# Constant-weight matmuls into an unread bank, in TensorE's waits of a hybrid block

## The chip, the cores and the metric

The kernel runs on one core of a Trainium2 chip. The metric is the device time of one execution in microseconds (us). The engines are TensorE (PE in the profile; PEld is its weight load), VectorE (DVE), ScalarE (ACT), GpSimd (POOL) and SyncE (SP), which here only starts transfers. Every engine runs its own instruction stream in order, and they meet at semaphores.

## The reference, cut to what matters

The input is 8 sequences of 256 rows of 128 numbers. Four residual layers follow each other, each behind a layer norm: a state-space layer, a mixture-of-experts feed-forward, attention with mixed heads, and the same feed-forward again.

```python
x = u                                         # (8, 256, 128), float32
x = x + ssm(layernorm(x))                     # Win and Wout divided by max(largest singular value, 1)
x = x + ffn(layernorm(x))                     # 8 experts, the best 2 of each row, and a shared expert
x = x + attention(layernorm(x))               # 16 heads of 8
x = x + ffn(layernorm(x))

def ffn(x):                                   # per row
    scores = softmax(x @ w_router.T); the two best, normed to sum 1 -> cw
    y = sum over experts of cw * ((silu(x @ wg) * (x @ wu)) @ wd)
    return y + (silu(x @ wg_s) * (x @ wu_s)) @ wd_s
```

The largest singular values of the two weights come from powers of the Gram matrix: six rounds of three squarings, with a scaling by the trace in each round.

## The kernel before, in words

All of the 2048 rows stay in SBUF. Work on them goes by four chunks of 512 rows. Most products are made in three passes (`split3`, L183 to L187): operands are split into a high part of a shorter type and a low part, and high x high, high x low, low x high add up in one PSUM bank.

**Late squarings.** `squarings(i)` (L1089) is one round on TensorE: three times a wait for `square_kept`, two 128x128 products (four instructions), and behind the first of them a wait for `trace_part` and the trace product (L1098). Rounds 2 to 5 run between DVE's, ACT's and POOL's elementwise work of the state-space layer, whose order is written by hand at L613 to L645. DVE's part of a squaring is the copy back (`keep_step`, L503), the diagonal and its sum (`trace_step`, L486 and L487) and the scaling (`scale_step`, L492 to L496). In between DVE runs `bound` (L565, the minimum, one half of the rows at a time), `difference` (L575), `sum_of_squares` (L570), `discriminant` (L580) and `norm` (L586). ACT squares what `bound` gave (L941), and POOL multiplies and adds (L335, L340). In rounds 3 and 4 half of one projection (`project(3, ...)`, L1123 to L1126) follows the squarings on TensorE. Squares lie in bank 2, traces in bank 3, that projection in banks 4 to 7.

**First turning of a feed-forward.** `feed_forward(f)` (L1140) begins, behind what is left of the layer before it (`before`, in the second one the last turning of the attention output, L1346), with `turn_chunk(0)` and `logits(0)`. `turn_chunk(0)` waits for the normed rows (DVE, L468) and transposes them into bank 7 (L1150). ACT copies the high part out (L961), DVE makes the low part (L680), ACT copies the whole (L965), and `logits(0)` (L1156) waits for that. Then `chunk(0)` sends gate and up products without a stop (L185 to L187); ACT makes Silu of the gates (L975). Behind its second Silu ACT makes the router's exponentials (L969), from which DVE makes the experts' weights (L716 to L720) and POOL spreads them (L352, L359), before POOL norms the second chunk (L311, L370). TensorE stops there until POOL has made the low part of a product (L376), and starts again with a down product (L185).

In the first feed-forward bank 4 is written next by `spread_weights` (L1160), behind the logits; in the second its last reader is the attention's accumulation (L865).

Of the kernel before, what the change touches and what calls it, by code (L numbers as in the profile page):

```python
# [69 lines left out]
def build(nc, x, w_in_out, w_ssm, w_ssm_out, ssm_cols, log_gamma, w_router, w_gate, w_up, w_down,  # L70
          w_qkv, w_pre, w_post, w_attn_out, b_attn_out, rope, ident, expert_no, out):
    with ExitStack() as ctx:
        def sb(name, shape, dt=F32):
            return ctx.enter_context(nc.sbuf_tensor(name, shape, dt))
# [20 lines left out]
        WSH, WSL = sb("WSH", [P, 4, P], F32R), sb("WSL", [P, 4, P], F32R)  # L95
# [57 lines left out]
        bank = [PS[:, n * CHUNK:(n + 1) * CHUNK] for n in range(8)]  # L153
# [70 lines left out]
        def trace_bank(i):  # L224

            return bank[5] if i == 1 else bank[3]

        def square_bank(i):

            return (bank[4] if i <= 1 else bank[2])[:, 0:2 * P].rearrange("p (m n) -> p m n", m=2)  # L230
# [844 lines left out]
        def _(pe):  # L1075
# [10 lines left out]
            last.then_inc(square_ready, 1)  # L1086
            pe.wait_ge(ones_ready, 1)

            def squarings(i):  # L1089

                for n in range(SQUARINGS):
                    pe.wait_ge(square_kept, i * SQUARINGS + n + 1)
                    for m in range(2):
                        last = nc.tensor.matmul(square_bank(i)[:, m, :], POW[:, m, :], POW[:, m, :], start=True, stop=True)
                    last.then_inc(square_ready, 1)
                    if n == 0:
                        pe.wait_ge(trace_part, i + 1)
                        nc.tensor.matmul(trace_bank(i)[:, 0:2], ones[:, :], tr2[:, 0:2], start=True,  # L1098
                                         stop=True).then_inc(trace_ready, 1)

            squarings(0)
            for c in range(CHUNKS):
                turn(NA, c, xn[c], turn_bank(c))
# [11 lines left out]
            for m in range(3):  # L1115
                project(m)
            pe.wait_ge(SA["tb"], HALVES)
            squarings(1)
            pe.wait_ge(square_kept, 2 * SQUARINGS + 1)
            pe.wait_ge(SA["tc"], HALVES)  # L1120
            for i in range(2, ROUNDS):
                squarings(i)
                if i == 3:  # L1123
                    project(3, 0, CHUNKS // 2)
                if i == 4:
                    project(3, CHUNKS // 2, CHUNKS)  # L1126
            for c in range(CHUNKS):
# [3 lines left out]
                for t in range(c * CT, (c + 1) * CT):  # L1131
                    last = nc.tensor.matmul(PS[:, t * P:(t + 1) * P], F[7][:, t * P:(t + 1) * P], WSO[:, :],
                                            start=True, stop=True)
                last.then_inc(SA["y"], 1)
                if c == 0:
                    pe.wait_ge(trace_part, ROUNDS + 1)
                    nc.tensor.matmul(trace_bank(ROUNDS)[:, 0:4], ones[:, :], tr2[:, 0:4], start=True,
                                     stop=True).then_inc(trace_ready, 1)

            def feed_forward(f, then=None, before=None):  # L1140
                N, R, G = NF[f], SR[f], SE[f]

                def turn_chunk(c):
                    pe.wait_ge(N["xn"], c + 1)
                    if c > 0:
                        pe.wait_ge(R["index"], c)
                    if c > 2:
                        pe.wait_ge(G["res"], c - 2)
                    for t in range(CT):
                        last = nc.tensor.transpose(bank[7][:, t * P:(t + 1) * P], xn[0][:, t * P:(t + 1) * P], ID[:, :])  # L1150
                    last.then_inc(N["turned"], 1)

                def logits(c):
                    pe.wait_ge(N["xt"], c + 1)
                    for t in range(CT):
                        last = nc.tensor.matmul(LOGITS[:, t, :], xT[0][:, t * P:(t + 1) * P], WR[:, :],  # L1156
                                                start=True, stop=True)
                    last.then_inc(R["logit"], 1)
# [10 lines left out]

                if before:  # L1170
                    before()
                turn_chunk(0)
                logits(0)

# [38 lines left out]
                def chunk(c):  # L1213
                    last = c == CHUNKS - 1
                    for k in range(KT):
                        n = c * KT + k
                        gate(c, k)
                        up(c, k)
                        if k == (4 if c == 0 else 2):
                            spread_weights(c)  # L1220
                        if n >= LAG:
                            down(n - LAG)
                        if k == (6 if c == 0 else 0) and not last:
                            turn_chunk(c + 1)
                        if k == (8 if c == 0 else 3) and not last:
                            logits(c + 1)
                        if k == (8 if last else 9) and c > 0:
                            if last and then:
                                pe.wait_ge(NB["xt"], 1)
                            turn_back(c - 1)  # L1230
                        if last and then:
                            then(k)
# [18 lines left out]
            pe.wait_ge(w_hi, 5)  # L1251
            pe.wait_ge(w_lo, 4)
            feed_forward(0, start_of_attention)


# [97 lines left out]
            project_out(CHUNKS - 1)  # L1353

            feed_forward(1, before=lambda: turn_out(CHUNKS - 1))


# [64 lines left out]
```

## Time and profile before

| | |
|---|---|
| median of 3 runs | 676.7 us (676.67 to 677.69) |
| the profiled execution | 678.02 us |
| its span, from the first to the last instruction | 676.2 us |
| mean granted TensorE clock | 0.937 |
| TensorE, VectorE, ScalarE, GpSimd busy | 584.8, 526.3, 449.2, 388.8 us |
| HBM traffic | 5.07 MB read, 1.05 MB written |

How to read it: the profiled execution has its own time, which need not be the median, and its span leaves out what lies ahead of the first and behind the last instruction. The granted clock is a share of TensorE's full 2.4 GHz; 0.50 is 1.2 GHz. A busy TensorE is not one at its peak, since the ends of matmuls are modelled and each has a tail that overlaps the next one. What counts for the time is the chain of waits, the work that was last at each step.

### The profile page before, as it was taken

The numbers are of one execution on the slowest core, as the hardware profiler recorded it, in microseconds if no ns is written. First come the engines' busy times: TensorE is split into PE (matmuls) and PEld (weight loads), VectorE is DVE, ScalarE is ACT, GpSimd is POOL, SyncE is SP. The second block draws the span as 40 slices with busy tenths as digits, with TensorE's granted clock in tenths as the row PEclk, the third lists the DMA queues.
The fourth block names the chain that finished last, engine by engine and source line by source line (L and its number), as shares of the span: only waits on it lengthen the run. The fifth ranks groups of instructions, "written<-read, shape, count | busy, mean of one in ns | idle before, by whom it ended". The sixth has DMA issues, their size and how long they took to land.

```text
span 676.2 us, 11782 instructions
## 1 busy us (share of the span) xinstructions
PE 584.8 (86%) x3194; PEld 501.5 (74%) x3194; DVE 526.3 (78%) x1213; ACT 449.2 (66%) x1096; POOL 388.8 (57%) x455
## 2 busy tenths in 40 slices
PE   3652636799999989899999999999999869999996
PEld 2532435577788777899999999999999547787884
DVE  4979896657758878799999989899888674685754
ACT  2373511465665554999999999999999454665653
POOL 1556171756757556765565556565654165776654
PEclk9985667899999999999999999999999898999999
DMA  8000001000000000000000000000000000000001
GB/s 266 4 0 0 1 0 32 1 0 2 0 1 1 0 1 0 2 0 0 0 0 0 0 0 0 0 0 1 0 1 1 1 0 1 0 17 0 17 1 32
DMA packets 6783, 6.49 MB, mean 10 GB/s; under 512 B 1248, under 2 KB 5600, under 8 KB 6752
## 3 DMA queue, kind: packets, MB, share of 16 engines
q1 hardware_dynamic: 6752, 6.12, 3.0%
q8 instruction: 14, 0.23, 0.1%
q14 instruction: 17, 0.14, 0.1%
HBM read 5.07 MB, written 1.05 MB: 9 GB/s over the span
## 4 chain that ended last, share of the span: by engine, by line
PE 64%; DVE 14%; POOL 10%; issue 5%; ACT 4%; DMA 1%; POOLq 0%; SPq 0%; ACTq 0%; DVEq 0%
PE PS L1302 16%; PE PS L185 12%; PE PS L186 12%; PE PS L187 12%; PE PS L1322 8%; POOL HL L376 4%; POOL FW L370 3%; DVE FW L468 2%; POOL rs L311 1%; PE PS L1156 1%; DVE DIAG L486 1%; DMA X<-x 1%; POOL cwx L359 1%; DVE stats L456 1%; ACT L969 1%
## 5 line engine op out<-in xcount | busy, mean ns | idle before, releaser
L376 POOL TENSOR_TENSOR HL<-F,HH 128x512 fp32r<-128x512 f32 x104 | 133.7, 1293 | 95.3 <-ACT HH L981 95.3
L432 POOL TENSOR_TENSOR F<-F,rz 128x256 f32<-128x256 f32 x128 | 79.0, 617 | 101.1 <-DVE rz L850 100.5
L1302 PE MATMUL PS<-F,FW 128*128 (+1 forms) x512 | 131.3, 380 | 0.1
L1052 ACT ACTIVATE F<-PS,nmax 128x256 f32<-128x256 f32 x256 | 120.6, 484 | 3.0 <-DVE nmax L859 3.0
L975 ACT ACTIVATE F<-PS 128x512 f32<-128x512 f32 x104 | 62.2, 599 | 72.7 <-PE PS L187 71.2
L735 DVE TENSOR_TENSOR F<-F,PS 128x512 f32<-128x512 f32 x88 | 60.3, 685 | 61.8 <-ACT F L975 51.3
L854 DVE TENSOR_TENSOR HL<-PS,HH 128x512 fp32r<-128x512 f32 x128 | 88.5, 691 | 22.9 <-ACT HH L1047 21.2
L185 PE MATMUL PS<-HH,VH 128*128 128x256 f32 x256 | 95.8, 374 | 0.2 <-DVE HL L854 0.2
L1302 PEld LDWEIGHTS PS<-F,FW 128*128 128x128 f32 x512 | 87.6, 190 | 7.2 <-issue 0.3
L859 DVE TENSOR_REDUCE nmax<-PS 128x2 f32<-128x512 f32 x128 | 87.1, 681 | 0.1
L739 DVE TENSOR_TENSOR F<-F,PS 128x512 f32<-128x512 f32 x104 | 71.5, 687 | 17.8 <-PE PS L187 14.2
L1047 ACT CAST HH<-PS 128x512 fp32r<-128x512 f32 x128 | 75.4, 589 | 11.1 <-PE PS L1322 1.1
L426 POOL TENSOR_TENSOR FW<-F,WPRE 128x256 f32 (+1 forms) x128 | 78.6, 615 | 3.5 <-issue 1.5
L981 ACT CAST HH<-F 128x512 fp32r<-128x512 f32 x104 | 64.0, 616 | 23.1 <-DVE F L739 23.1
L1322 PE MATMUL PS<-ID,F 128*128 128x128 f32 x512 | 77.0, 273 | 2.4 <-POOL F L432 1.7
L186 PE MATMUL PS<-HL,VH 128*128 128x256 f32 x256 | 72.1, 282 | 0.0
L187 PE MATMUL PS<-HH,VL 128*128 128x256 f32 x256 | 71.6, 280 | 0.0
L1058 ACT ACTIVATE F<-F,rz 128x256 f32<-128x256 f32 x128 | 66.3, 518 | 0.0
L865 DVE SCALAR_TENSOR_TENSOR F<-PS,WPOST,F 128x256 f32 (+1 forms) x128 | 61.5, 480 | 0.4 <-PE PS L187 0.4
L1322 PEld LDWEIGHTS PS<-ID,F 128*128 128x128 f32 x512 | 59.3, 140 | 3.2 <-POOL F L432 3.2
L185 PE MATMUL PS<-HH,WDH 128*128 128x512 f32 x104 | 44.2, 425 | 13.9 <-POOL HL L376 13.5
L1052 ACT ACTIVATION_READ_ACCUMULATOR F<-PS,nmax 128x1 f32 x256 | 54.1, 211 | 0.0
(187 smaller groups left out, 1263.0 us busy)
## 6 DMA issues: line engine op xcount, KB each, us to landing
out<-X SPq DMA_DIRECT2D x4, 256.0 KB, 2.3
FW<-w_gate SPq DMA_DIRECT2D x1, 832.0 KB, 5.5
FW<-w_up SPq DMA_DIRECT2D x1, 832.0 KB, 7.1
FW<-w_down SPq DMA_DIRECT2D x1, 832.0 KB, 9.1
FW<-rope SPq DMA_DIRECT2D x1, 512.0 KB, 3.5
WQ<-w_qkv SPq DMA_DIRECT2D x1, 320.0 KB, 5.9
WS<-w_ssm SPq DMA_DIRECT2D x1, 256.0 KB, 5.9
WN<-w_in_out SPq DMA_DIRECT2D x1, 128.0 KB, 2.1
```

Source lines behind the costliest of these rows:

```text
L185: nc.tensor.matmul(out_ap, wh, mh, start=start, stop=False)
L186: nc.tensor.matmul(out_ap, wh, ml, start=False, stop=False)
L187: return nc.tensor.matmul(out_ap, wl, mh, start=False, stop=stop)
L376: nc.gpsimd.tensor_tensor(HL[n % 5][:, :], HF[n % 4][:, :], HH[n % 5][:, :].bitcast(F32), ALU.subtract).then_inc(G["lo"], 1)
L426: nc.gpsimd.tensor_tensor(QP[k][:, :], QT[:, bass.ts(x // HEADS, T)], WPRE[:, bass.ds(x % HEADS, 1)].broadcast_to([P, T]), ALU.mult).then_ ...
L432: nc.gpsimd.tensor_tensor(PN[k][:, T:2 * T], PN[k][:, T:2 * T], rz[k][:, 1:2].broadcast_to([P, T]), ALU.mult).then_inc(SH["pn"], 1)
L854: nc.vector.tensor_tensor(PTL[k][:, :], bank[2 + k % 2][:, :], PTH[k][:, :].bitcast(F32), ALU.subtract).then_inc(SH["lo"], 1)
L859: nc.vector.tensor_reduce(nmax[k][:, :], score_bank(k)[:, :].rearrange("p (i j) -> p i j", j=T), AX.X, ALU.max, negate=True).then_inc(SH[" ...
L1047: nc.scalar.copy(PTH[k][:, :], bank[2 + k % 2][:, :]).then_inc(SH["hi"], 1)
L1052: last = nc.scalar.activation(PN[k][:, i * T:(i + 1) * T], score_bank(k)[:, i * T:(i + 1) * T], ACT.Exp, bias=nmax[k][:, i:i + 1], accum_o ...
L1302: last = nc.tensor.matmul(score_bank(k)[:, i * T:(i + 1) * T], QP[k][:, i * P:(i + 1) * P], KF[:, bass.ts(x // HEADS, T)], start=True, sto ...
L1322: last = nc.tensor.transpose(bank[2 + k % 2][:, j * T + i * P:j * T + (i + 1) * P], PN[k][:, i * T + j * P:i * T + (j + 1) * P], ID[:, :])
```

## The change

A function `spin` sends a number of matmuls, all with the same constant weights (the first 128 columns of `WSH`) and the same 512 columns of `WSH` as the moving operand, into a bank that nobody reads before it is written anew. They wait for nothing and raise no semaphore. Three stand behind each squaring of the rounds 2 to 5 (behind the trace product where there is one), eight ahead of the first turning of the first feed-forward, five ahead of that of the second (behind the last turning of the attention output), and five behind the first turning of both, ahead of the logits. That is 36 + 13 + 10 = 59.

```diff
+            def spin(to, turns):
+
+                for _ in range(turns):
+                    nc.tensor.matmul(to[:, :], WSH[:, 0, :], WSH[:, :, :].rearrange("p m n -> p (m n)"), start=True, stop=True)
+
             def squarings(i):
 
                 for n in range(SQUARINGS):
...
                         pe.wait_ge(trace_part, i + 1)
                         nc.tensor.matmul(trace_bank(i)[:, 0:2], ones[:, :], tr2[:, 0:2], start=True,
                                          stop=True).then_inc(trace_ready, 1)
+                    if i >= 2:
+                        spin(bank[0], 3)
...
                     for t in range(CT):
                         last = nc.tensor.transpose(bank[7][:, t * P:(t + 1) * P], xn[0][:, t * P:(t + 1) * P], ID[:, :])
                     last.then_inc(N["turned"], 1)
+                    if c == 0:
+                        spin(bank[4], 5)
...
                 if before:
                     before()
+                spin(bank[4], 8 if f == 0 else 5)
                 turn_chunk(0)
                 logits(0)
```

## Rows read from the trace of the kernel before

**Rows 1.** The page's first line.

```profile
span 676.2 us, 11782 instructions
```

**Rows 2.** Windows, TensorE: stretch, its length, busy (instructions), granted clock, DMA share, GB/s.

```profile
49.00:76.00 27.00, 11.96 (x38) 0.50 0.00 1
...
106.80:110.10 3.30, 0.00 (x0) 1.00 0.00 0
110.20:120.30 10.10, 8.08 (x25) 0.50 0.17 52
130.70:137.40 6.70, 4.03 (x10) 0.50 0.00 0
272.00:275.00 3.00, 1.17 (x7) 1.00 0.00 0
533.00:536.70 3.70, 1.84 (x10) 1.00 0.02 4
...
557.30:564.10 6.80, 6.10 (x17) 0.50 0.00 0
```

**Rows 3.** Chain of waits in order of time: start, us, engine and line.

```profile
56.55 1.23 PE PS L1094 x4
...
58.28 1.24 PE PS L1094 x4
...
110.16 1.10 PE PS L1150 x4
...
113.26 1.88 PE PS L1156 x8
...
119.22 0.60 ACT F L975
...
143.18 1.06 PE PS L1156 x8
144.24 0.33 PE PS L185
144.57 0.23 PE PS L186
...
535.28 0.67 PE PS L1150 x4
...
537.95 1.88 PE PS L1156 x8
...
543.85 0.60 ACT F L975
```

**Rows 4.** Timeline of TensorE at 71 and 534: start, us, line, operation.

```profile
71.16 1.22 PE L1094 MATMUL PS<-POW 128*128 128x128 f32 x4 [2.51 <-DVE POW L503]
72.03 0.77 PE L185 MATMUL PS<-XH,WSH 128*128 x1
72.61 0.63 PE L186 MATMUL PS<-XL,WSH 128*128 x1
73.03 0.63 PE L187 MATMUL PS<-XH,WSL 128*128 x1
...
534.30 0.65 PE L1346 MATMUL PS<-ID,FW 128*128 128x128 f32 x4 [0.78 <-ACT FW L1064]
```

**Rows 5.** Timeline of DVE and POOL, 59 to 75.

```profile
59.89 0.69 DVE L565 TENSOR_SCALAR F<-F 128x1024 f32<-128x1024 f32 x1
60.00 2.78 POOL L335 TENSOR_TENSOR FW<-F 128x1024 f32<-128x1024 f32 x1 [6.75 <-ACT F L941]
...
60.48 2.57 DVE L486 TENSOR_TENSOR DIAG<-POW,ID 128x256 f32<-128x256 f32 x1
...
70.85 2.36 POOL L340 TENSOR_TENSOR FW<-F,FW 128x1024 f32<-128x1024 f32 x1 [2.30 <-DVE FW L570]
71.03 3.27 DVE L580 SCALAR_TENSOR_TENSOR FW<-FW,F 128x1024 f32<-128x1024 f32 x1
...
74.55 1.21 DVE L580 SCALAR_TENSOR_TENSOR FW<-FW,F 128x1024 f32<-128x1024 f32 x1
```

## The prediction, made before the change was run

> **What bounds the kernel now.** Read the span first [rows 1]: 676.2 us, in an execution that took 678.02 us, so 1.8 us lie around the span. The median of the runs is 676.7 us, 1.3 us below this execution, and all three shown (676.67 to 677.69) lie below it; the sum is made against 678.02 and then moved down by those 1.3 us.
>
> Next come the windows [rows 2], where the granted clock is to be seen: 0.50 is 1.2 GHz, 1.00 is 2.4 GHz. It is 0.50 through the late squarings (49 to 76), still 1.00 while TensorE does nothing for 3.30 us before the first turning, and behind that idle stretch 0.50 for ten us, with TensorE busy for 8.08 of them. Before the second turning there are gaps too (busy 1.84 of 3.70 us, clock 1.00), and the logits behind it take as long as behind the first. Each feed-forward also has a later cold stretch, behind a wait for POOL (130.7 to 137.4 and 557.3 to 564.1).
>
> Last the chain of waits [rows 3] says where cold work is paid for. At the first turning it runs through TensorE's transposes (1.10 us), ACT and DVE, TensorE's logits (1.88 us) and the first gate and up products, until ACT's second Silu at 119.22; from there ACT's exponential, DVE's weights and POOL, in a row, hold everything until TensorE restarts. The second feed-forward is the same from 535.28 to 543.85. In the squarings the chain touches TensorE only at 56.55 and 58.28; behind these it is DVE, ACT and POOL. What bounds the attention in between is TensorE at full clock, which the change doesn't touch: a gain ahead of it moves everything behind.
>
> **The change, part by part.** It removes nothing, and adds 59 matmuls of 512 columns with no wait and no semaphore: 36 in the squarings, 13 and 10 around the turnings. They queue on TensorE alone; no DMA and no other queue is touched. What they can do is hold TensorE up, and hold its clock up.
>
> *Price of one.* A product of the same form takes 0.58 us behind another kind of matmul when cold and 0.42 to 0.43 behind its like (72.03 to 72.61 to 73.03 [rows 4]); at full clock 0.33 and 0.23 (144.24 and 144.57 [rows 3]). So three cost 1.44 us cold; five 1.25 and eight 1.94 at full clock.
>
> *First turning.* The eight fall into the 3.30 us without TensorE work [rows 2], the five into the 2.0 us between the turning's end (110.16 + 1.10) and the logits (113.26) [rows 3]. Both fit at full clock and cost nothing; should the eight run cold (0.58 + 7 x 0.43 = 3.59) they would hold the turning by 0.3 us. If the clock stays at 1.00, the turning takes 0.67 as at 535.28 rather than 1.10: 0.43 saved. From the start of the logits to the second Silu is 119.22 - 113.26 = 5.96 us now. At full clock it is 1.06 for the logits and 0.33 + 8 x 0.23 = 2.17 for the nine products, 3.25 with the wake-up of ACT: 2.71 saved. Together **-3.15 us**. Late next is the same chain behind ACT's exponential; POOL's clearing of the attention sums and DVE's mixing are done earlier than it. Does the clock stay? It fell behind 3.30 us of nothing. After the change no idle stretch here is longer than about 1.4 us (3.30 less 1.94). The nearest row where it held is 272 to 275: TensorE busy for 1.17 of 3.00 us, at 1.00 throughout. The nearest where it was lost is 533 to 536.7, with more busy time but then idle up to the logits at 537.95 [rows 3], 2.0 us behind the turning's end at 535.95. The changed stretch has shorter idle times than that, so I take that it holds; the rivals carry the other reading.
>
> A page speaks against it. In the Trainium skill, TensorE: Matmul & The Clock Gate, Part 4: PE-mode transpose, says that transposes don't count as busy for the clock. By it only the spins would speak for the clock there, and the time would be that of the third or fourth case, 675.5 or 678.3. No row here separates transposes from other work, so the trace neither agrees nor disagrees.
>
> *Second turning.* The saving from the logits on is 543.85 - 537.95 = 5.90 against 3.25: 2.65 us. But the transposes were warm already (0.67), and here the five stand behind the last transposes of the attention output (534.30 [rows 4]) and ahead of a turning that is due at 535.28. Those transposes occupy 0.45 us (0.65 less the tail), the five 1.25: the turning starts at about 536.0, 0.7 us late (0.5 if the five overlap by a tail, 0.9 if the transposes hold for all of 0.65). Waiting behind it are ACT's copy, DVE's low part and the logits, all on the chain. Net **-1.95 us**. The second five fit in the 2.0 us before the logits.
>
> *Late squarings.* Nothing is gained on the chain: at 56.55 the clock is 0.50 and TensorE has been idle for most of the time before it. The cost is order. A squaring occupies TensorE for 0.87 (71.16 to 72.03 [rows 4]); with 1.44 of spins the next cannot start before 56.55 + 2.31 = 58.86, against 58.28: 0.58 late. This moves DVE's copy and with it its bound (L565) from 59.89 [rows 5] to 60.47. So far it leads POOL's 60.00 by 0.11 us; then it is behind. The rows show DVE and POOL passing one at a time here: POOL's op takes 2.78 us when it starts under DVE's bound and 2.36 at 70.85; DIAG, on a quarter of the elements, takes 2.57 us beside POOL; and the first L580 takes 3.27 us beside POOL where the second, alone, takes 1.21. So the bound is held until 60.00 + 2.36 and ends, with 0.69, at 63.05; ACT's second square and POOL's second product follow it late, so DIAG, its sum (0.7 together) and one op of 1.21 pass first, to 64.95. From there POOL (2.36) and DVE (1.21) take turns three times, to 75.65: POOL's L335, L340, L340, DVE's L575, L570 and the first L580. That L580 now ends at 71.03 + 3.27 = 74.30: **+1.3 us**. The ends are 0 (the delay is hidden by POOL, as DIAG's wait now is) and +2.0 (one more POOL op waited for); the walk lies between and I take it. The other spins there end before DVE's next copy, at either clock. The trace matmul and its spins come behind a DVE wait, so they hold nobody.
>
> *The restarts behind POOL.* The cold stretches hold 4.03 and 6.10 us of TensorE time [rows 2]; half of that is what the lower clock costs. Both move with everything else, and each may become as short as the one or as long as the other: 0, with ±1.0 us.
>
> **Sum:** +1.3 - 3.15 - 1.95 = -3.8 us; 678.02 - 3.8 = 674.2 against the profiled execution, 676.7 - 3.8 = **672.9 us** against the median.
>
> **Rivals.** *Second case*: the late squarings cost 0 to 0.6, as POOL's op ends when it ends; for it speaks that DIAG already waits for that, against it the 0.11 us of lead. 671.6 to 672.2 us. *Third case*: the clock holds at one turning only. At the second that loses 2.65 and gives 672.9 + 2.65 = 675.5; at the first it loses 2.71, 675.6. For it speaks 533 to 536.7, behind which the clock was lost although TensorE had worked; against it that the spins fill the idle time on both sides of that turning. *Fourth case, slower*: the clock falls between turning and logits at both places. The point that decides is the granted clock at the start of the logits. Then only 0.43 is saved, while the block of 0.7 and the squarings' 1.3 are paid: +1.6, 678.3 us. The page's rule is the way there. *Fifth*: the change doesn't do what it says; the products lie in idle time, and the clock is 0.50 wherever it is now: 676.7.
>
> **How the numbers follow.** First case 0.52, second 0.22, third 0.13, fourth 0.10, fifth 0.03. Faster or slower by over 0.2% (1.35 us, about what a measurement of this kernel can tell from no change) begins at 675.35 and 678.05. Faster 0.77 (the first two, and a part of the third in which the restarts come out short), same 0.13, slower 0.10. The range takes the first three with the restarts' ±1.0 and the squarings' ends: 670.6 (671.6 less 1.0) to 676.0 (675.5 and some of the 1.0).
>
> **What would show it.** Right: granted clock 1.00 from 103.4 to the first restart and through the second turning; logits 1.06 us at both places; the time from the logits to the second Silu near 3.25; the second turning late behind five products; DVE's second bound held by POOL at about 60.5, and the first L580 ending 1.3 us later. Wrong: logits of 1.88 us behind a clock of 0.50 (then the third or fourth case), or a squaring chain unchanged up to 76 (the second).

## The result, and the profile after

The changed kernel takes 672.82 us (median of 6 runs, 672.50 to 673.38); the kernel before takes 677.62 us in its six runs (676.67 to 677.82). The ratio is 0.9934, 95% interval 0.9921 to 0.9947: 4.8 us less by the medians and 4.5 by the ratio, clear of noise. The forecast was 672.9, in 670.6 to 676.0. Part of that closeness is luck: the forecast was a change of -3.8 us from a median of 676.7, and three more runs moved that median up by 0.9.

The profiled execution took 672.95 us with a span of 671.1, against 678.02 and 676.2 [rows 1], 5.1 less. First its chain of waits, at the places of [rows 3] (lines have moved: L1092 is the spin, L1099 the squaring, L1157 the turning, L1165 the logits, L1356 the last turning of the attention output):

```profile
56.98 1.22 PE PS L1099 x4
58.20 1.28 PE PS L1092 x3
59.48 0.76 PE PS L1099 x4
...
60.68 2.64 DVE F L565
63.32 0.34 DVE DIAG L486
...
111.19 0.67 PE PS L1157 x4
...
113.86 1.06 PE PS L1165 x8
...
117.14 0.60 ACT F L975
...
531.96 0.66 PE PS L1356 x4
532.61 1.15 PE PS L1092 x5
533.77 0.45 PE PS L1157 x4
...
536.23 1.06 PE PS L1165 x8
...
539.50 0.60 ACT F L975
```

To be seen: the spins stand on the chain at two places, between two squarings (58.20) and ahead of the second turning (532.61). Between them and what they should win, the logits: 1.06 us instead of 1.88 at both places. From their start to the second Silu it is 117.14 - 113.86 = 3.28 and 539.50 - 536.23 = 3.27 us, where it was 5.96 and 5.90.

Then TensorE's windows (stretch, length, busy and instructions, granted clock, DMA share, GB/s):

```profile
108.00:111.00 3.00, 1.71 (x8) 1.00 0.01 3
111.20:117.00 5.80, 4.93 (x27) 1.00 0.34 90
117.00:131.00 14.00, 8.73 (x38) 1.00 0.00 2
131.70:135.00 3.30, 3.30 (x10) 0.50 0.00 0
...
533.60:540.00 6.40, 5.54 (x31) 1.00 0.00 0
553.60:558.30 4.70, 4.66 (x11) 0.50 0.01 3
```

The clock stays at 1.00 (2.4 GHz) where it fell to 0.50 behind the idle stretch of [rows 2], and the cold stretches left are those behind the waits for POOL, 3.30 and 4.66 us of TensorE time against 4.03 and 6.10.

Last, DVE and POOL in the late squarings, as in [rows 5]:

```profile
60.43 2.35 POOL L335 TENSOR_TENSOR FW<-F 128x1024 f32<-128x1024 f32 x1 [6.76 <-ACT F L941]
60.60 2.72 DVE L565 TENSOR_SCALAR F<-F 128x1024 f32<-128x1024 f32 x1
...
68.47 3.36 DVE L570 TENSOR_TENSOR FW<-FW,F 128x1024 f32<-128x1024 f32 x1
...
72.09 3.27 DVE L580 SCALAR_TENSOR_TENSOR FW<-FW,F 128x1024 f32<-128x1024 f32 x1
```

DVE's bound has lost its place: it starts 0.17 us behind POOL's product instead of 0.11 ahead of it, and takes 2.72 us instead of 0.69.

To see where the time went, each profile is cut at the starts of the same operations. A: from the first `bound` (L565) to the first mixing (L667). B: from there to the first feed-forward's first turning. C: from that turning to the router's exponential (the second entry of L969, behind its table load). D: from the last turning of the attention output to the second feed-forward's first turning. E: as C, there. F and G: from the down product behind the wait for POOL to the second chunk's logits, in the first and the second feed-forward. For the kernel before A is 105.34 - 58.15 = 47.19 us, for the changed one 106.45 - 58.58 = 47.87.

| us | A | B | C | D | E | F | G |
|---|---|---|---|---|---|---|---|
| before | 47.19 | 4.82 | 10.97 | 0.98 | 10.48 | 9.81 | 10.76 |
| changed | 47.87 | 4.74 | 7.86 | 1.65 | 7.79 | 9.51 | 10.08 |
| difference | +0.68 | -0.08 | -3.11 | +0.67 | -2.69 | -0.30 | -0.68 |

The differences sum to -5.51. The first `bound` itself came 0.43 us later (58.58 against 58.15), and that isn't the change's doing: the chain was as late at the scaling before it (43.88 against 43.47, L492), and the first of the added products starts at 52.41. -5.51 + 0.43 = -5.08 is the difference of the spans. What lies between the stages didn't change: 391.12 and 391.17 us, for instance, from the second chunk's logits in the first feed-forward to the last turning of the attention output.

### The profile page after: what moved, and what is told of

The parts are those of the page before. It is cut to its first block, busy times and chain, and to the rows that moved or that the text cites. A ratio compares the mean times of both kernels' runs of the same rounds, so it can differ in the third digit from the quotient of the medians.

```text
span 671.1 us, 11900 instructions
## 1 busy us (share of the span) xinstructions
PE 592.2 (88%) x3253; PEld 505.8 (75%) x3253; DVE 526.5 (78%) x1213; ACT 449.2 (67%) x1096; POOL 388.9 (58%) x455
## 4 chain that ended last, share of the span: by engine, by line
PE 65%; DVE 13%; POOL 10%; issue 5%; ACT 4%; DMA 1%; POOLq 0%; SPq 0%; ACTq 0%; DVEq 0%
PE PS L1312 16%; PE PS L185 12%; PE PS L186 12%; PE PS L187 12%; PE PS L1332 8%; POOL HL L376 4%; POOL FW L370 3%; DVE FW L468 1%; POOL rs L311 1%; PE PS L1165 1%; DVE DIAG L486 1%; POOL cwx L359 1%; DMA X<-x 1%; ACT L969 1%; DVE WDH L533 1%
```

## The experiments

The theory to be tested: all of the gain comes from the clock around the turnings; the squarings' products only cost; the products ahead of the second turning only block. The main rival: the squarings' products prepare the clock for what follows. Four kernels ran first, each timed beside the kernel before (its median was 677.52 us there). The changed kernel wasn't timed again in these sets; kernels of different sets are best compared by their ratios to the kernel before, and the changed kernel's is 0.9934.

**Without the squarings' products.**

```diff
-                    if i >= 2:
-                        spin(bank[0], 3)
```

> The changed kernel without the three products behind each late squaring; those around the turnings stay. Theory: the products around the turnings earn all, and those in the squarings only cost, because DVE's second bound (L565) loses its place ahead of POOL's product (L335). So that bound takes 0.69 us again instead of 2.72, the stage up to the first mixing ends 0.6 to 0.7 us earlier, the logits stay at 1.06 us in both feed-forwards, and the time is about 672.1 us (ratio to before 0.992), with 1.0 either way for the two cold restarts behind POOL. Rival: the squarings' products prepare the clock for the first turning; then the logits there take 1.88 us again and the time is 675 us or more.

672.78 us (671.87 to 674.95), ratio 0.9933 (0.9919 to 0.9948). In time it can't be told from the changed kernel, so the saving of 0.7 us isn't shown by the median. The profiled execution shows it: DVE's bound is back ahead of POOL,

```profile
60.28 0.68 DVE L565 TENSOR_SCALAR F<-F 128x1024 f32<-128x1024 f32 x1
60.88 2.58 DVE L486 TENSOR_TENSOR DIAG<-POW,ID 128x256 f32<-128x256 f32 x1
```

A is 47.19 as before the change, and the logits are at 1.06 in both feed-forwards. F took back 0.76 of it in this execution (10.27 against 9.51), as the restart came to be cold for longer. The rival that the turning needs the squarings' products falls.

**Only the squarings' products.**

```diff
-                    if c == 0:
-                        spin(bank[4], 5)
...
-                spin(bank[4], 8 if f == 0 else 5)
```

> The kernel before, with the three products behind each late squaring and nothing around the turnings. Theory: slower than before by 0.6 to 0.7 us (ratio 1.001), 1.0 either way for the restarts; L565 at 2.7 us, logits at 1.88 us in both feed-forwards. Rival: the squarings' products are worth something by themselves, through the higher clock that they bring at about 60 us; then faster than before by 0.5 us or more, with the first mixing (L667) earlier.

678.56 us (677.29 to 680.39, 12 runs), ratio 1.0017 (1.0009 to 1.0026): slower, by 1.0 us. The bound waits, A is 47.87, the logits take 1.87 us:

```profile
59.87 2.62 DVE L565 TENSOR_SCALAR F<-F 128x1024 f32<-128x1024 f32 x1
```

Alone they are a loss, of 0.68 us in the trace. By the interval the loss is 0.6 to 1.8 us, so the trace's 0.68 is all of it that is shown.

**Without the five ahead of the second turning.**

```diff
-                spin(bank[4], 8 if f == 0 else 5)
+                if f == 0:
+                    spin(bank[4], 8)
```

> The changed kernel without the five products ahead of the second feed-forward's first turning; the five behind that turning stay. Theory: they block the turning by 0.67 us and aren't needed, as the clock was still 1.00 at that turning before the change; the five behind it hold the clock through to the logits. Then the logits stay at 1.06 us and the time is about 672.1 us. Rival: they are needed, the clock falls, the logits take 1.88 us, and 0.7 us less block stands against 2.7 us of cold work: about 674.8 us.

673.34 us (671.71 to 674.41), ratio 0.9935 (0.9921 to 0.9950): no difference to the changed kernel in time. In the trace D is 0.98 again and E stays at 7.85, so these five are a pure block of 0.67 us. In the profiled execution another block, at the first turning, more than outweighs that: B is 5.90, 1.16 us longer. The output projection ahead of it (L1139) ran cold in this execution, and so did the eight behind it:

```profile
106.08 3.79 PE L1139 MATMUL PS<-WSO,FW 128*128 128x128 f32 x16 [1.18 <-DVE FW L610]
109.51 3.27 PE L1092 MATMUL PS<-WSH 128*128 128x512 f32 x8
112.62 0.60 PE L1157 MATMUL PS<-ID,FW 128*128 128x128 f32 x4
```

The turning has no idle time before it: it waited for the eight. So products that are free at 2.4 GHz can cost 1.2 us in an execution in which they start late and cold. Whether the other executions were held up in the same way isn't shown, so why the median doesn't fall stays open.

**Transposes in place of the products around the turnings.**

```diff
+            def turns_of_weights(to, turns):
+
+                for n in range(turns):
+                    nc.tensor.transpose(to[:, (n % 4) * P:(n % 4 + 1) * P], WS[:, n % 4, :], ID[:, :])
...
-                        spin(bank[4], 5)
+                        turns_of_weights(bank[4], 11)
...
-                spin(bank[4], 8 if f == 0 else 5)
+                turns_of_weights(bank[4], 18 if f == 0 else 11)
```

> The changed kernel with transposes of the same weights in place of the products around the turnings, as many as take about the same time (18 for 8, 11 for 5); the squarings' products stay. If transposes don't count as busy for the clock, it falls before the logits of both feed-forwards, which take 1.88 us again, and the time is about 678 us (the changed kernel's 672.8 and 2.7 at each). If they count like products, the clock stays at 1.00, logits 1.06, and the time is 672.8 us, give or take 0.5 for their own length.

674.45 us (672.84 to 675.46), ratio 0.9954 (0.9940 to 0.9969). The clock held at both turnings (windows of TensorE; in the first of these rows there are only transposes and idle time):

```profile
108.40:111.60 3.20, 1.91 (x18) 1.00 0.00 0
111.70:119.00 7.30, 6.48 (x39) 1.00 0.25 72
532.80:537.10 4.30, 3.50 (x30) 1.00 0.00 0
537.10:543.00 5.90, 5.85 (x30) 1.00 0.00 0
```

C and E are 7.86 and 7.80, as with products, and ahead of the first logits TensorE did nothing but transposes from 108.4 to 114.35. Transposes held the clock in this execution. The median is 1.6 us over the changed kernel's (1.4 by the ratios); the profile shows nothing that costs as much (D 1.69 against 1.65, F and G 0.4 longer together), so that rest is open. The three slowest executions are 2.1 to 2.6 us over the changed kernel's median, nearly what one lost turning costs; they weren't profiled, so it isn't shown that the clock held in every execution.

A second set asked which products hold the clock, and whether the same can be done behind POOL (the kernel before had a median of 677.18 us there).

**Without the eight ahead of the first turning.**

```diff
-                spin(bank[4], 8 if f == 0 else 5)
+                if f == 1:
+                    spin(bank[4], 5)
```

> The changed kernel without the eight products ahead of the first feed-forward's first turning; the five behind it and all others stay. Theory: without them TensorE is idle for over 3 us before that turning, the clock falls there as it did before the change, and the five behind it, with the turning, don't bring it back in time: turning 1.10 us, logits 1.88 us, cold products up to the second Silu, 3.1 us lost, 675.9 us. Rival: the five alone are enough, logits 1.06 us, 672.8 to 673.3 us.

673.25 us, ratio 0.9948 (0.9934 to 0.9962), and two answers in one kernel: five runs took 673.09 to 674.49, one 677.32. The profile is of that one:

```profile
109.00:112.00 3.00, 0.04 (x1) 1.00 0.00 0
112.30:122.50 10.20, 10.20 (x30) 0.50 0.18 53
```

There the clock fell as in the kernel before, logits 1.87 us, C 10.61. The five products behind the turning ran cold too (2.48 us), and didn't bring the clock back before 122.5. So the theory holds in this execution. The five others weren't profiled; by their times they lost at most 1.7 us against the changed kernel's median, less than the 2.7 of a lost turning, so in these the five behind it seem to have been enough, or nearly.

**Without the five behind the turnings.**

```diff
-                    if c == 0:
-                        spin(bank[4], 5)
```

> The changed kernel without the five products behind the first turning of either feed-forward; the eight and the five ahead stay. Theory: the clock is lost between turning and logits at one place at least, where 2 us of idle time come back; each such loss is 2.7 us, so 675.5 us with one and 678.2 us with both. Rival: those ahead are enough, as idle stretches of 2 us alone cost no clock: 672.8 us.

678.39 us (675.37 to 680.04), ratio 1.0016 (1.0000 to 1.0032): all of the gain is gone. In the profiled execution the clock falls at the first feed-forward's logits, and in the second just behind them:

```profile
111.30:114.40 3.10, 1.08 (x8) 1.00 0.02 5
114.60:121.30 6.70, 6.70 (x18) 0.50 0.21 78
536.40:541.00 4.60, 2.58 (x18) 1.00 0.00 0
541.20:544.50 3.30, 3.30 (x9) 0.50 0.00 0
```

C is 10.05, E 8.63. Without these ten products the others gain nothing.

**More products, in the wait for POOL.**

```diff
+                        if n == 5:
+                            spin(bank[7], 18)
                         if n >= LAG:
                             down(n - LAG)
```

> The changed kernel with 18 more products into bank 7, in each feed-forward, ahead of the third down product of the first chunk, that is in the wait for POOL behind which TensorE restarts cold. At full clock they take 0.33 + 17 x 0.23 = 4.2 us of the 4.75 us wait. Theory: the two cold stretches behind the restarts (3.8 and 4.7 us long in the changed kernel's profile) are worth half their length each, if TensorE bounds what follows; they go, and the time is 672.8 - 4.2 = 668.6 us. Rival: what follows is bound by POOL's low parts and norming, which go at their own pace; then the products after the restart are at 0.23 us, but the time stays at 672 to 672.8 us.

670.10 us (668.79 to 670.64), ratio 0.9901 (0.9885 to 0.9916). TensorE's timeline:

```profile
125.81 4.26 PE L1092 MATMUL PS<-WSH 128*128 128x512 f32 x18
130.71 0.50 PE L185 MATMUL PS<-HH,WDH 128*128 128x512 f32 x1 [0.63 <-POOL HL L376]
131.04 0.40 PE L186 MATMUL PS<-HL,WDH 128*128 128x512 f32 x1
```

The 18 end before POOL's low part is there, the restart is warm, and F and G are both 7.97, from 9.51 and 10.08: 3.65 us in the profiles, 2.7 in the medians and 2.2 by the ratios, against 4.2 expected. The rival, that POOL paces what follows, falls. Half of a cold stretch was a little too much to expect: a product takes 0.43 us cold and 0.23 warm, which makes 4.0 of the 8.5 us. The rest of the gap, and why the medians give less still, is open.

**All that helped, without what cost** (restart products, no squarings' products, no five ahead of the second turning).

> Restart products as in the run before, and neither the squarings' products nor the five ahead of the second turning. Theory: the parts add up, 668.6 - 0.7 - 0.7 = 667.2 us. Rival: the five ahead of the second turning or those in the squarings are needed (see the runs on them): 670 us or more.

668.19 us (667.32 to 668.77), ratio 0.9871 (0.9856 to 0.9886). It beats both kernels: 9.0 us below the one before, nearly twice the gain of the change. A 47.17, B 4.73, C 7.85, D 0.97, E 7.85, F and G 7.96: A to E are within 0.06 us of the lower value of the table, F and G below both. The time is 1.0 over the expectation: by the medians the restarts gave 1.5 less than expected and the two removals together 0.5 more.

A third set varied the eight in that kernel (the kernel before had a median of 677.51 us there).

```diff
                 if f == 0:
-                    spin(bank[4], 8)
+                    spin(bank[4], 4)
```

> The fastest kernel so far (restart products, no squarings' products, no five ahead of the second turning) with four instead of eight ahead of the first turning. Theory: the eight hold the clock over the 3.4 us of idle time there, but hold the turning by 0.4 to 1.2 us where the output projection before them runs cold; four take half of that time, so the turning is never late (4.74 us behind the first mixing), and the clock is lost no more often: about 667.8 us against 668.2. Rival: four leave an idle stretch that loses the clock in some executions; then those are longer by 2.7 us and the spread is over 3 us.

```diff
-                if f == 0:
-                    spin(bank[4], 8)
```

> The same kernel with none ahead of the first turning; the five behind it stay. Theory: as without the eight in the changed kernel, most executions keep the clock and some lose it before the logits: 668.2 us in the median, with single ones 3 to 4 us longer. Rival: the eight are needed as soon as the squarings' products are gone, because the output projection alone doesn't bring the clock up; then the median is 671 us or more.

> The fastest kernel so far again, unchanged, with the eight, beside the two others on the same chip: 668.2 us (667.3 to 668.8).

Four: 669.43 us (667.72 to 669.48), ratio 0.9871 (0.9855 to 0.9888). None: 669.05 us (668.58 to 671.10), 0.9872 (0.9855 to 0.9888). Eight again: 669.12 us (668.46 to 670.79), 0.9881 (0.9862 to 0.9899), 0.9 over its first set. The three can't be told apart in time, so neither the 667.8 us expected of four nor a need for the eight is shown. In the profiles of the first two the turning ran cold (1.03 and 1.09 us) and the logits for a part, C 8.45 with four and 8.69 with none against 7.86 with eight; A, F and G are 47.18 and 7.96 to 7.97 in all three.

The three took 0.9 to 1.2 us more than the kernel with the eight took in the set before. Their profiles show a stretch, not touched by the products, that costs as much. The stage from the second chunk's logits to the last turning of the attention output, which takes 391.10 to 391.25 us in all ten profiles of the change and the first two sets, takes 392.70 to 392.94 in these three. At the start of the attention the clock fell to 0.50 in these, and in the ten others it didn't. For the kernel with the eight this stage is 1.76 us longer than in its first set, and its span 1.3 us.

Whether the eight are worth their place on average stays open. In the three profiles with fewer than eight, C is 0.6 (four), 0.8 and 2.8 us (none) longer; where the projection before them runs cold, the eight hold the turning by up to 1.2 us.

## Why the prediction was right, point by point

**First turning, forecast -3.15: measured -3.19** (B and C: -0.08 - 3.11). The steps hold one by one: turning 0.67, logits 1.06, logits to second Silu 3.28 for a forecast 3.25, and the spins lie in idle time (1.48 us are left ahead of the turning, 0.87 ahead of the logits). Two reasons given for it are weaker than the text took them to be. One is that all idle times would be kept short by the eight: without the eight, five of six executions show no lost turning by their times. The other is the row in which the clock held, 272 to 275 [rows 2]. The kernel with four ran the same piece of work earlier and lost the clock behind it:

```profile
267.40:270.40 3.00, 1.18 (x7) 1.00 0.00 0
270.60:273.80 3.20, 3.20 (x14) 0.50 0.01 5
```

TensorE did the same there (1.18 us in 7 instructions, against 1.17 in 7), with the other outcome. One row in which the clock held says that it can hold, not that it will. The text also allowed 0.3 us for a turning held up by cold products; where the projection before them was cold as well, it was 1.16.

**Second turning, forecast -1.95: measured -2.02** (D and E: +0.67 - 2.69). The block was forecast at 0.7, the saving at 2.65. That the five ahead cost 0.7 us was seen, that they aren't needed was left open; the profile of the run without them shows both, its median neither.

**Late squarings, forecast +1.3: measured +0.68.** The mechanism is the one foreseen: the next squaring late, DVE's copy with it, and the bound, once 0.11 us ahead of POOL's product, now behind it and lasting 2.72 us. One step came out otherwise. The squaring started 0.57 us late (59.28 against 58.28, less the 0.43 by which the whole execution was late), but by then the products had brought the clock up from 0.50, in TensorE's windows:

```profile
59.30:60.70 1.40, 1.40 (x8) 0.76 0.06 12
```

So it took 0.94 us instead of 1.22, and the bound started only 0.28 us late, not 0.58. That was still more than its lead of 0.11.

The rule for who waits stands in the Trainium skill, SBUF — State Buffer, Who interferes with whom: DVE and GpSimd share one pair of ports, whoever comes first keeps it for the whole instruction, and a tensor_scalar can need it too. The traces agree: the bound takes 0.69 us when it starts ahead of POOL's op and 2.72 behind its start.

The term that was mis-sized is the walk behind the bound. Measured from the bound's end, the walk gave 75.65 - 63.05 = 12.60 us to the end of the first L580; it was 72.09 + 3.27 - 63.32 = 12.04, since the turns of POOL and DVE overlap and took 3.3 to 3.5 us each, not 2.36 + 1.21. And the bound ended 2.89 us behind the start of POOL's op, not 3.05. These 0.72 are the whole difference between 1.35 and the 0.63 by which L580 ended late (75.36 against 74.30, less 0.43). That there is a cost is certain: seven profiles with these products have A at 47.87 to 47.89, and all six without have 47.17 to 47.19. Its size speaks rather for the second case, 0 to 0.6, than for the 1.3 of the first; the bound that lost its lead is the mechanism of the first. Part of the delay was indeed hidden, as the second case has it: DIAG (L486), which lasted 2.57 us beside POOL before, now takes 0.41 behind the bound.

**The restarts, forecast 0 with ±1.0: measured -0.98** in the profiled execution. They move with the execution, not with the change: over the kernels that leave them as they were, F is 9.46 to 10.27 and G 9.91 to 10.76. The term was right as a range; the text left unsaid what could be had there, 3.65 us in the profiles and 2.2 to 2.7 in the times.

**The sum.** Forecast -3.8; the stages give -5.51, the medians -4.8. The gap of 1.7 in the stages is 0.6 from the squarings, 1.0 from the restarts and 0.1 from the turnings. The rivals: the third and fourth cases (clock lost at one turning or both) are what the runs without the eight and without the five behind show, at 677.3 in one execution and 678.4 in the median, for forecasts of 675.6 and 678.3. They were real dangers: without the ten behind the turnings the gain is gone, and with them but without the eight one execution of six still lost it. The fourth case also leaned on the rule on transposes in the Trainium skill, TensorE: Matmul & The Clock Gate, Part 4: PE-mode transpose. The run with transposes does not bear it out: with nothing else on TensorE for 6 us the clock stayed at 1.00 up to the logits, in the one execution that was profiled, and there the measurement decides.

## What to carry to other kernels

Where a chain passes through TensorE right behind a wait, look at the granted clock there, and fill the wait with products that end before the wait does; put them next to the work that is to run warm, and in every such wait, the ones in mid-stream too. Leave them out where the next TensorE step is due sooner than they end, above all ahead of a step that decides which of two engines comes first at a shared resource: there a delay of 0.3 us made a DVE instruction of 0.69 us last 2.72. And cut the profiles into stages between the same operations before judging a part: stage A repeated to 0.02 us where the medians of two sets of runs of one kernel differed by 0.9, and the stages also show where that came from.

## What the runs showed of the hardware that was not expected

The clock's fall is not fixed by the program. One execution of the kernel without the eight lost it, and took 2.8 to 4.2 us longer than the five others. One and the same stretch at the start of the attention, which no kernel changes, kept it in ten of the thirteen profiles and lost it in three, at 1.5 to 1.8 us each; all three belong to the set that was run last, and why is open. The output projection ahead of the first turning, too, ran cold in some executions and warm in others; with the eight behind it this moved the turning by up to 1.2 us.

Transposes alone, with idle times of up to 1.4 us between them, kept the clock at 1.00 over 6 us in the profiled execution.

Executions already differ before the change's first effect: the scaling ahead of it (L492) started between 42.98 and 44.61 us in the first ten profiles. Between the kernel before and the changed one this is cold TensorE again: the chain has the third projection's products at 0.43 us each up to 41.90 in the one and up to 42.64 in the other. Products in the wait ahead of it weren't tried. By the code all eight banks hold unread results when that wait begins; in the profile of the kernel before, ACT has read four of them by 36.7, and the wait ends at 38.27.
